# Cross-attention: four score banks, two single maxima banks, halves of a unit reduced separately

### Which function is being tuned?

```python
Q = Q / math.sqrt(dh)
scores = jnp.einsum('bqghd,bkgd->bghqk', Q, K)
scores = scores + m * rel[None, None, None]        # a slope per head times (key - query)
scores = jnp.where(mask[:, None, None, None, :], scores, neg)
w = jax.nn.softmax(scores, axis=-1)
out = jnp.einsum('bghqk,bkgd->bqghd', w, V)
```

### Which lines change?

Scores get four banks of 512 columns instead of two, and a score waits for the exponential four before it (in the last group, still two). The maxima keep two banks of 512 columns instead of two pairs. Each half of a unit is a matmul with a semaphore of its own and is reduced alone into `mx_parts`; after the last unit of a group one small reduction joins the halves into `mx`, and "ext" waits for that. In the first group, ahead of all scores, the maxima use four banks. The last group's output tiles go to the two maxima banks and two score banks.

```diff
+        mx_parts = sb("mx_parts", [P, 2, UNITS, 2])
...
-        ps_s = [ctx.enter_context(nc.psum_tensor(f"c_ps_s{n}", [P, S], F32)) for n in range(2)]
-        ps_mx = [ctx.enter_context(nc.psum_tensor(f"c_ps_mx{n}", [P, S2], F32)) for n in range(2)]
+        ps_s = [ctx.enter_context(nc.psum_tensor(f"c_ps_s{n}", [P, S], F32)) for n in range(4)]
+        ps_mx = [ctx.enter_context(nc.psum_tensor(f"c_ps_mx{n}", [P, S], F32)) for n in range(2)]
...
+        def score_bank(n):
+
+            return ps_s[n % (4 if n < SLOTS * (GROUPS - 1) else 2)][:]
+
+        def mx_bank(i, m, c):
+
+            return (ps_mx + ps_s[2:] if i == 0 else ps_mx)[(2 * m + c) % (4 if i == 0 else 2)][:]
...
-                    pe.wait_ge(mx_taken, UNITS * (job[1] + 1))
+                    pe.wait_ge(mx_joined, job[1] + 1)
...
-                seq = UNITS * i + m
-                if seq >= 2:
-                    pe.wait_ge(mx_taken, seq - 1)
                 for c in range(2):
-                    n = nc.tensor.matmul(ps_mx[m % 2][:, c * S:(c + 1) * S], q[0:MX_ROWS, g, j, t * P:(t + 1) * P],
-                                         k[0:MX_ROWS, g, c * S:(c + 1) * S], start=True, stop=True)
-                n.then_inc(mx_done, 1)
+                    seq = 2 * (UNITS * i + m) + c
+                    if i:
+                        pe.wait_ge(mx_taken, seq - 1)
+                    elif seq >= 4:
+                        pe.wait_ge(mx_taken, seq - 3)
+                    nc.tensor.matmul(mx_bank(i, m, c), q[0:MX_ROWS, g, j, t * P:(t + 1) * P],
+                                     k[0:MX_ROWS, g, c * S:(c + 1) * S], start=True, stop=True).then_inc(mx_done, 1)
...
-                if n >= 2:
+                if i == GROUPS - 1:
                     pe.wait_ge(exp_done, n - 1)
-                nc.tensor.matmul(ps_s[n % 2][:], k[:, g, kt * P:(kt + 1) * P], q[:, g, j, :], start=True, stop=True).then_inc(s_done, 1)
+                elif n >= 4:
+                    pe.wait_ge(exp_done, n - 3)
+                nc.tensor.matmul(score_bank(n), k[:, g, kt * P:(kt + 1) * P], q[:, g, j, :], start=True, stop=True).then_inc(s_done, 1)
...
-                dve.wait_ge(mx_done, UNITS * i + m + 1)
-                nc.vector.tensor_reduce(out=mx[:, i % 2, m:m + 1], in_=ps_mx[m % 2][:], axis=AX.X, op=ALU.max).then_inc(mx_taken, 1)
+                for c in range(2):
+                    seq = 2 * (UNITS * i + m) + c
+                    dve.wait_ge(mx_done, seq + 1)
+                    nc.vector.tensor_reduce(out=mx_parts[:, i % 2, m, c:c + 1], in_=mx_bank(i, m, c), axis=AX.X,
+                                            op=ALU.max).then_inc(mx_taken, 1)
+                if m == UNITS - 1:
+                    dve.wait_ge(mx_taken, 2 * UNITS * (i + 1))
+                    nc.vector.tensor_reduce(out=mx[:, i % 2, :], in_=mx_parts[:, i % 2], axis=AX.X,
+                                            op=ALU.max).then_inc(mx_joined, 1)
```

More of the change, by code:

```diff
@@ L628, in cross_attention @@
         mx_taken = sem("mx_taken")
+        mx_joined = sem("mx_joined")
         inverted = sem("inverted")
@@ L654, in bank @@
             if job[0] == "out" and job[1] == B - 1:
-                return ps_mx[job[2] // 2][:, job[2] % 2 * S:(job[2] % 2 + 1) * S]
+                return (ps_mx + ps_s[2:])[job[2]][:]
             return ps_job[:]
@@ L855, in exps @@
                     act.wait_ge(summed, ADDS * of + 2 * (max(kt, 1) - 1) + p + 1)
-                nc.scalar.activation(exp_tile(n), ps_s[n % 2][:], ACT.Exp).then_inc(exp_done, 1)
+                nc.scalar.activation(exp_tile(n), score_bank(n), ACT.Exp).then_inc(exp_done, 1)
             def take_context(i):
@@ L941, in work @@
                         if piece == 0:
-                            pe.wait_ge(mx_taken, UNITS * GROUPS)
+                            pe.wait_ge(mx_taken, 2 * UNITS * GROUPS)
+                            pe.wait_ge(exp_done, SLOTS * (GROUPS - 1))
                         pe.wait_ge(normalised, G * b + piece + 1 + (t if piece == G - 1 else 0))
```

### Where does the old version spend its time?

The page is one execution under the profiler, slowest core; times in us unless marked ns, Lnnn a source line. Parts: engine busy times, 40 slices in busy tenths (PEclk is TensorE's granted clock), DMA queues, the critical chain, the costliest instruction groups (busy, mean ns, idle before and its releaser), DMA issues. The chain is left out here.

```text
span 1361.2 us, 14719 instructions
## 1 busy us (share of the span) xinstructions
PE 1185.0 (87%) x5306; PEld 595.0 (44%) x5306; DVE 842.8 (62%) x1059; ACT 649.0 (48%) x1064; POOL 755.5 (56%) x421
## 2 busy tenths in 40 slices
PE   5999888867889999999999999988758888888866
PEld 2443433443434454445444454433215455455443
DVE  0778586764656556766666567653267677677672
ACT  0153455430445555465545555455325555655643
POOL 1010011100579889888888988879434564564661
PEclk9999998987889999999999999988979999999997
DMA  9375263315121213112031211040020000000000
GB/s 341 113 308 178 70 200 124 139 35 136 32 79 24 47 36 98 24 24 46 20 93 24 48 36 36 1 148 1 0 67 1 17 8 17 16 9 16 16 16 16
DMA packets 43735, 90.53 MB, mean 67 GB/s; under 512 B 6328, under 2 KB 22588, under 8 KB 43088
## 3 DMA queue, kind: packets, MB, share of 16 engines
q1 hardware_dynamic: 33712, 53.61, 13.6%
q0 software_dynamic: 6048, 32.25, 6.6%
q10 hardware_dynamic: 3904, 3.74, 0.8%
HBM read 59.15 MB, written 12.47 MB: 53 GB/s over the span
## 5 line engine op out<-in xcount | busy, mean ns | idle before, releaser
L808 POOL TENSOR_TENSOR c_acc<-c_acc,c_probs 128x1024 f32<-128x1024 f32 x186 | 436.0, 2382 | 9.4 <-ACT c_probs L856 8.9
L856 ACT ACTIVATE c_probs<-c_ps_s 128x512 f32<-128x512 f32 x512 | 295.2, 599 | 250.2 <-PE c_ps_s L973 237.7
L1043 DVE TENSOR_REDUCE c_mx<-c_ps_mx 128x1 f32<-128x1024 f32 x256 | 303.8, 1213 | 171.1 <-PE c_ps_mx L962 170.2
L973 PE MATMUL c_ps_s<-c_q,c_k 128*128 128x512 f32 x512 | 275.5, 559 | 27.2 <-DMA c_q<-c_top 14.1
L306 PE MATMUL a_ps_qkv<-a_w_qkv,a_xT 128*128 128x512 f32 x384 | 175.4, 617 | 14.6 <-DMA a_xT<-in_xT_t 8.0
L962 PE MATMUL c_ps_mx<-c_k,c_q 101*128 101x512 f32 x512 | 173.6, 422 | 9.9 <-DMA c_q<-parts_later 6.6
L973 PEld LDWEIGHTS c_ps_s<-c_q,c_k 128*128 128x128 f32 x512 | 95.2, 192 | 188.3 <-ACT c_probs L856 109.5
L808 POOL TENSOR_TENSOR c_acc<-c_probs 128x1024 f32<-128x1024 f32 x32 | 75.4, 2378 | 120.0 <-PE c_ps_job L928 68.6
L987 PE MATMUL c_ps_pv<-c_probs,parts_later 128*32 128x512 f32 x1024 | 139.0, 615 | 0.9 <-ACT c_probs L856 0.9
L306 PEld LDWEIGHTS a_ps_qkv<-a_w_qkv,a_xT 128*128 128x128 f32 x384 | 75.9, 199 | 110.1 <-issue 93.8
L962 PEld LDWEIGHTS c_ps_mx<-c_k,c_q 101*128 101x128 f32 x512 | 99.3, 200 | 56.2 <-issue 27.9
(11 more groups left out here) (165 smaller groups left out, 1722.1 us busy)
## 6 DMA issues: line engine op xcount, KB each, us to landing
parts_later<-in_w_ffn POOLq DMA_DIRECT2D x32, 768.0 KB, 7.1
c_q<-parts_later SPq DMA_DIRECT2D x188, 64.0 KB, 2.0
ctxT<-in_ctxT SPq DMA_DIRECT2D x4, 2048.0 KB, 9.4
w_quantized<-a_w_ints POOLq DMA_DIRECT2D x18, 384.0 KB, 3.3
c_k<-parts_later SPq DMA_DIRECT2D x48, 128.0 KB
out<-f_res SPq DMA_DIRECT2D x16, 256.0 KB, 2.0
a_w_qkv<-in_w_qkv SPq DMA_DIRECT2D x3, 1024.0 KB, 11.5
a_xT<-in_xT_t SPq DMA_DIRECT2D x12, 256.0 KB, 5.5
```

Of the source, the lines that this page charges most:

```text
L808: nc.gpsimd.tensor_tensor(to, old, pair_tile(n), ALU.add).then_inc(summed, 1)
L856: nc.scalar.activation(exp_tile(n), ps_s[n % 2][:], ACT.Exp).then_inc(exp_done, 1)
L973: nc.tensor.matmul(ps_s[n % 2][:], k[:, g, kt * P:(kt + 1) * P], q[:, g, j, :], start=True, stop=True).then_inc(s_done, 1)
L1043: nc.vector.tensor_reduce(out=mx[:, i % 2, m:m + 1], in_=ps_mx[m % 2][:], axis=AX.X, op=ALU.max).then_inc(mx_taken, 1)
```

### How fast was the old version?

| what | value |
|---|---|
| median of 3 runs | 1363.23 us (1362.48 to 1364.35) |
| the profiled execution: time, span | 1363.05 us, 1361.2 us |
| TensorE matmul busy | 1185.0 us (87%) |
| VectorE busy | 842.8 us (62%) |
| ScalarE busy | 649.0 us (48%) |
| GpSimd busy | 755.5 us (56%) |
| mean granted TensorE clock | 0.955 |

### What was expected?

The prediction took TensorE, running its queue in order, to set the pace in cross-attention. A loss of 3.3 us minus 0.9 us given back, times 15 groups, made 36 us: 1399 us, range 1370 to 1422.

### Did it help?

The edit cost 3.9% of the run time.

| | before | after |
|---|---|---|
| median | 1363.21 us (4 runs, 1362.48 to 1364.35) | 1417.3 us (4 runs, 1413.44 to 1418.17) |
| ratio, with its 95% interval | | 1.039 (1.0372 to 1.0409) |
| the profiled execution: time, span | 1363.05 us, 1361.2 us | 1413.44 us, 1411.6 us |
| TensorE matmul busy | 1185.0 us (87%) | 1207.6 us (86%) |
| VectorE busy | 842.8 us (62%) | 868.7 us (62%) |

The account below looks back on a forecast made before the run.

Parts of the forecast that it names:

- both terms of the sum: In cross-attention's head groups: 3.3 us a group lost through the maxima banks, 0.9 us a group given back by the scores.
- The pace is TensorE's, in program order: In cross-attention TensorE runs its queue in order, ScalarE and VectorE mostly wait; the change counts through TensorE's stalls.
- A pair of units in slots with no other job costs 0.8 to 1.0 us, and the reduction of half a unit takes 0.66 us: In bare slots the second unit's halves must wait for the first's reductions: 0.8 to 1.0 us lost, with the weight load.
- Three such pairs and some reductions held up by a reciprocal or a subtraction, 3.3 us a group, 49.5 us in all: Pairs in slots 0 and 1, 3 and 4, 6 and 7, some later; reciprocal or subtraction adds: 3.3 us a group.
- Four score banks give back 0.9 us a group, 13.5 us in all: Scores may run four exponentials ahead instead of two; of their matmuls' 13.1 us waits, 0.9 us returns in each of 15 groups.
- Nothing is won at the group boundary, since score 0 waits there for the row of maxima: Between head groups, the deeper score banks gain nothing, because score 0 waits for the row of maxima.

### Why the kernel became slower, and which steps of the prediction held

The kernel was forecast to become slower, 1399 us in a range of 1370 to 1422, and it took 1417.3 us: slower for the reason that was given, but near the upper end of the range, as both terms of the sum were off in the same direction.

The main cause is the loss of one unit of lookahead between TensorE and VectorE. Before, two units of 1024 columns had a pair of banks each, and TensorE could put down a second unit while VectorE reduced the first. After, one unit's two halves fill both maxima banks, and the next unit's halves wait for those reductions, with weight loads behind the waits. With the halves still reduced one by one, but with four maxima banks and two score banks, the kernel took 1362.05 us, against 1363.45 us before a ratio of 0.9988 (0.9974 to 1.0001); with two maxima banks it takes 1417.3.

**The pace is TensorE's, in program order.** Held. The loss is found in TensorE's own waits, 112.5 us of maxima loads waiting for VectorE against 14.9 before, and VectorE, busy 62% either way, waits longer for TensorE as well. The Trainium skill, page "Trainium Kernel Development and Optimization", section "Best Practices", says that consistent bubbles can mean that SBUF or PSUM ran out; here that fits, since the bubbles come and go with the number of maxima banks.

**A pair of units in slots with no other job costs 0.8 to 1.0 us, and the reduction of half a unit takes 0.66 us.** Held, with one exception. The reduction took 682 ns. In one group followed slot by slot in the traces before and after, the pairs in slots 0, 1 and 6, 7 lost 0.97 and 0.94 us, the pair in slots 3, 4 only 0.42, since the scores there had already waited 0.4 us for ScalarE before. With reductions of 256 columns (416 ns) and all else as in the change, the kernel took 1365.0 us, so it is the length of the two reductions in a row that TensorE waits out, and not their number or the handoffs. The Trainium skill's page "VectorE: DVE Perf Modes", section on the TRN2 errata, has (N+151)/0.96 ns for an fp32 tensor_tensor of N columns. Applied to these reductions of 256, 512 and 1024 columns, which are another operation and read PSUM, it gives as an estimate 424, 691 and 1224 ns; the traces have 416, 682 and 1212.

**Three such pairs and some reductions held up by a reciprocal or a subtraction, 3.3 us a group, 49.5 us in all.** The right kind, but too small. With two score banks in use, where nothing can be given back by the scores, the kernel took 1417.98 us, 54.5 us over before, and in the profiled execution its 15 groups took 642.05 us against 583.32: 58.7 us, 3.9 a group. In the group followed slot by slot, the early pairs lost 2.33 us and the pair in slots 15 and 16, behind a subtraction and a reciprocal, 0.87 us.

**Four score banks give back 0.9 us a group, 13.5 us in all.** This step failed. The same kernel with two score banks took 1417.98 us against 1417.3 us with four: 0.7 us between the medians, which the spread of the runs does not resolve, and 4.5 us over the 15 groups of the two profiled executions. The 13.5 us were taken from the score matmuls' waits for ScalarE, 13.1 us before, as if all of that were free. These waits did vanish where there were four banks (13.1 to 1.4 us), but TensorE then waited for something else. By the timeline before, 9.4 of the 13.1 us lay between "ext" and the score 0 of the next group, which waits for the row of maxima anyway: with four score banks instead of two, the score matmuls' wait for that row went from 10.5 to 19.3 us over the 15 groups. In the slots of the maxima the new wait for VectorE takes up what the scores gain. With two score banks the score of slot 4 waited 0.43 us for ScalarE, and the unit of maxima behind it then waited less for VectorE; in both kernels the unit's second half loaded 2.34 to 2.35 us after slot 2 began. The place in the slots was followed in one group only. Whether four score banks would be worth more with the maxima's lookahead intact was not tried: each version here uses eight banks, and four maxima banks, the values and the jobs leave two of them.

**Nothing is won at the group boundary, since score 0 waits there for the row of maxima.** Nearly right as a size: from "ext" to score 0 the 15 groups took 71.5 us before and 65.2 after, some 0.4 us a group. The scores arrive earlier, and wait longer for the row of maxima (in one group 1.23 us of idle ahead of that load after, 0.81 before). The same reason should have been applied to the 13.1 us, as most of them stood there.

The sum came out at 36 us, and 54 were measured. In the profiled executions the 15 groups lost 58.7 us to the pairs, where 49.5 had been counted, and got back 4.5, where 13.5 had been counted: each of the two accounts for some 9 of the 18 us that were missing. By the medians it would be 5 and 13.

GpSimd's longer wait for the denominators (68.6 to 100.2 us) is a consequence: 31.6 us in 15 groups are 2.1 each, about as much later as TensorE reaches that job (2.33 us in the group that was followed), while GpSimd's additions take as long as before. With four maxima banks the wait was 67.9 us again.

### What carries over to other kernels?

Count buffers between two engines in units of the producer's burst, not in banks: two banks are double buffering only as long as one burst fills one of them. When banks are moved from one stream to another, price the stream that loses them at its tightest slots. Before a wait in the other stream is counted as a gain, look at what its queue waits for next: where that is another wait, in the same slots or at the next boundary, little comes back. With three maxima banks and three score banks the kernel took 1372.27 us, 45 of the 54 us back, so the first bank of slack is worth most of it.

### What did the runs show that was not expected?

With four single banks for the maxima, splitting each reduction of 1024 columns in two adds 17.9 us of VectorE time (842.8 to 860.7) and 272 instructions, and the kernel takes no longer: VectorE's waits for TensorE go from 161.0 to 139.8 us.

Reductions of 256 columns, with all else as in the change, took away 52 us: 1360 to 1388 us had been expected, and 1365.0 was measured, near the lower end. Some 6 to 10 us of it come from the first group's maxima, which run ahead of all scores and are paced by VectorE.
